# Weights and picked tables loaded behind the chunks of the first tile, and a second table picked for the first pair of tiles

### What does this kernel compute?

```python
e = jnp.stack([tbl_0[ids[:, 0]], ..., tbl_26[ids[:, 26]]], axis=1)      # (2048, 27, 128)
inter = jnp.einsum('bfd,bgd->bfg', e, e)[:, triu_i, triu_j]             # (2048, 351)
h = jnp.concatenate([e.reshape(B, -1), inter, dense_ctx], axis=1)       # (2048, 3823)
h = jnp.maximum(h @ W_top1 + b_top1, 0.0)                               # W_top1 (3823, 512)
h = jnp.maximum(h @ W_top2 + b_top2, 0.0)                               # W_top2 (512, 256)
y = h @ W_top3
```

### What does the change do?

The pair 0 is added to `SECOND`, so table 0 is picked for tiles 0 and 1 too, and its two gathers are gone. Three pairs of weights are loaded at once; two more are issued after the transposes of each chunk of the first tile, and not, as before, four pairs ahead of ACT's split. Table 1 is loaded behind the pairs 3 and 4 and split after chunk 1, table 0 behind the pairs 7 and 8 and split after chunk 2 (before, in tile 1). The small loads come later. Of the hot parts of pair 0, two are made and multiplied in chunk 2, four in chunk 3 and two in chunk 4.

```diff
-SECOND = [1, 2, 4, 6]
+SECOND = [0, 1, 2, 4, 6]
...
-TABLE_AFTER = 7
-W_AHEAD = 4
+W_FIRST = 3
+TABLES_AFTER = {0: 1, 2: 0}
+TABLE_SPLITS = {1: 1, 2: 0}
...
 def hots_in(tile, q):
     if tile.t == 0:
-        pair, slots = 0, [2, 3, 4, 4]
+        pair, slots = 0, [2, 3, 3, 4]
...
             def load_weights(j):
-                if j >= W_AHEAD:
-                    sp.wait_ge(w_hi_ready, j - W_AHEAD + 1)
                 sp.dma_start(w_raw[:, 2 * j:2 * j + 2, :]...).then_inc(w_loaded[j], 16)
...
-            for j in range(W_PAIRS):
+            for j in range(W_FIRST):
                 load_weights(j)
-                if j == TABLE_AFTER:
-                    load_first_pick_ids()
-                    load_table(1)
+            for q in range(NQ):
+                sp.wait_ge(transposed, tile_of(0).chunks(q))
+                for j in range(W_FIRST + 2 * q, min(W_FIRST + 2 * q + 2, W_PAIRS)):
+                    load_weights(j)
+                if q in TABLES_AFTER:
+                    load_first_pick_ids(TABLES_AFTER[q])
+                    load_table(TABLES_AFTER[q])
+            sp.dma_start(dense_sb[:, :], dense[:, :]).then_inc(dense_loaded, 16)
+            sp.wait_ge(transposed, tile_of(1).chunks(1))
             sp.dma_start(b2_sb[:, :], b2.partition_broadcast(P)).then_inc(small_loaded, 16)
             sp.dma_start(w3_sb[:, :], w3.partition_broadcast(P)).then_inc(small_loaded, 16)
-            sp.dma_start(dense_sb[:, :], dense[:, :]).then_inc(dense_loaded, 16)
...
-            load_table(0)
             sp.dma_start(side_ids_sb[:, :], side_ids[:, :]).then_inc(side_ids_loaded, 16)
...
# in both split loops (ACT and DVE)
-                        if q == 2:
-                            split_table(1)
+                        if q in TABLE_SPLITS:
+                            split_table(TABLE_SPLITS[q])
...
-                    if n == 1 and q == 3:
-                        split_table(0)
```

More of the change, by code:

```diff
@@ L298, in load_weights, with load_first_pick_ids @@
                              ).then_inc(w_loaded[j], 16)
-            def load_first_pick_ids():
-                sp.dma_start(pick_ids_sb[1][:, :], pick_ids[1, 0].partition_broadcast(P)).then_inc(pick_ids_loaded[1], 16)
+            def load_first_pick_ids(k):
+                sp.dma_start(pick_ids_sb[k][:, :], pick_ids[k, 0].partition_broadcast(P)).then_inc(pick_ids_loaded[k], 16)
             def load_table(k):
```

### What does the profiler show before the change?

The page is one execution under the profiler, slowest core; times in us unless marked ns, Lnnn a source line. Parts: engine busy times, 40 slices in busy tenths (PEclk is TensorE's granted clock), DMA queues, the critical chain, the costliest instruction groups (busy, mean ns, idle before and its releaser), DMA issues.

```text
span 531.0 us, 17298 instructions
## 1 busy us (share of the span) xinstructions
PE 504.1 (95%) x6440; PEld 413.3 (78%) x6440; DVE 265.5 (50%) x525; ACT 120.8 (23%) x217; POOL 381.8 (72%) x408
## 2 busy tenths in 40 slices
PE   0688999999999999999999999999999999999996
PEld 0476887888878888888888788788887888878774
DVE  2786854546363463536544452534636255354523
ACT  4974311211112111121211111121112112111111
POOL 6777777777777777777777777777777777777700
PEclk9989999999999999999999999999999999999999
DMA  8896222122222223222222213222122222222200
GB/s 265 245 281 192 53 66 64 52 59 56 64 58 54 57 57 72 60 56 54 63 57 56 58 52 77 58 53 60 52 67 58 53 58 53 56 57 54 57 12 2
DMA packets 26050, 39.50 MB, mean 74 GB/s; under 512 B 8151, under 2 KB 19294, under 8 KB 25966
## 3 DMA queue, kind: packets, MB, share of 16 engines
q0 software_dynamic: 12832, 26.31, 18.9%
q1 hardware_dynamic: 11550, 10.65, 6.7%
q10 hardware_dynamic: 1584, 1.44, 1.4%
HBM read 38.36 MB, written 0.01 MB: 72 GB/s over the span
## 4 chain that ended last, share of the span: by engine, by line
PE 76%; POOL 15%; issue 5%; DMA 2%; DVE 1%; ACT 0%; POOLq 0%; DVEq 0%
PE acc L699 17%; PE acc L703 17%; PE acc L700 17%; POOL rows L363 15%; PE trans L695 8%; PE gram L768 8%; DMA rows<-table,ids_sb 2%; PE picks L718 2%; PE picks L717 2%; PE misc L700 1%; PE misc L699 1%; PE misc L703 1%; PE misc L807 1%; PE misc L785 1%; DVE prod L581 0%
## 5 line engine op out<-in xcount | busy, mean ns | idle before, releaser
L363 POOL DMA_INDIRECT rows<-table,ids_sb x401 | 381.0, 950 | 123.2 <-issue 120.4
L699 PE MATMUL acc<-w_hi,emb_hi 128*128 128x512 f32 x408 | 172.2, 422 | 0.0
L703 PE MATMUL acc<-w_hi,emb_lo 128*128 128x512 f32 x408 | 162.2, 398 | 0.0
L700 PE MATMUL acc<-w_lo,emb_hi 128*128 128x512 f32 x408 | 161.8, 397 | 0.0
L561 DVE TENSOR_TENSOR emb_lo<-trans,emb_hi 128x512 fp32r<-128x512 f32 (+2 forms) x112 | 71.8, 641 | 179.9 <-ACT emb_hi L413 179.8
L413 ACT CAST emb_hi<-trans 128x512 fp32r<-128x512 f32 (+2 forms) x112 | 61.5, 549 | 333.6 <-PE trans L695 329.9
L703 PEld LDWEIGHTS acc<-w_hi,emb_lo 128*128 128x128 f32 x408 | 77.3, 189 | 19.1
L700 PEld LDWEIGHTS acc<-w_lo,emb_hi 128*128 128x128 f32 x408 | 77.6, 190 | 13.6
L699 PEld LDWEIGHTS acc<-w_hi,emb_hi 128*128 128x128 f32 x408 | 77.6, 190 | 13.6
L695 PE MATMUL trans<-ident,rows 128*128 128x128 f32 x401 | 65.9, 284 | 21.0 <-DMA rows<-table,ids_sb 20.8
L552 DVE COPY embT<-trans 128x512 f32<-128x512 f32 (+2 forms) x112 | 72.5, 648 | 9.8 <-PE trans L695 9.8
(11 more groups left out here) (72 smaller groups left out, 341.4 us busy)
## 6 DMA issues: line engine op xcount, KB each, us to landing
side_rows<-table SPq DMA_DIRECT2D x896, 0.5 KB
w_raw<-weights SPq DMA_DIRECT2D x16, 512.0 KB, 5.4
rows<-table,ids_sb POOLq DMA_INDIRECT x401, 2.5
pick_ids_sb<-pick_ids ACTq DMA_DIRECT2D x11, 128.0 KB, 3.8
table_raw<-picked SPq DMA_DIRECT2D x2, 512.0 KB, 7.3
ids_sb<-ids SPq DMA_DIRECT2D x1, 195.0 KB, 2.5
pick_ids_sb<-pick_ids SPq DMA_DIRECT2D x1, 128.0 KB
b_sb<-b SPq DMA_DIRECT2D x1, 128.0 KB, 4.9
```

What stands on the lines that cost most here:

```text
L363: nc.gpsimd.indirect_dma_start(rows[:, f, :], None, tables[f], bass.IndirectOffsetOnAxis(ap=ids_sb[:, tile.t * GATHERS + f:tile.t * GATHER ...
L699: nc.tensor.matmul(into, hi, weight_hi, start=first, stop=False)
L700: nc.tensor.matmul(into, hi, weight_lo, start=False, stop=False)
L703: return nc.tensor.matmul(into, lo, weight_hi, start=False, stop=final)
```

### How long did it take before?

| | before |
|---|---|
| median of 3 runs | 533.27 us (532.84 to 534.17) |
| profiled execution, its time | 532.8 us |
| its span in the profile | 531.0 us |
| PE busy | 504.1 us (95%) |
| POOL busy | 381.8 us (72%), 401 gathers |
| DVE busy | 265.5 us (50%) |
| ACT busy | 120.8 us (23%) |
| chain that ended last, by engine | PE 76%, POOL 15%, issue 5%, DMA 2% |

### What was predicted before the run?

PE and POOL were taken to bound the kernel together: 3 to 4 us idle less 1.6 us work gives PE about 2 us, POOL 2.5; after imperfect balance, 1.8 us off 533.3 makes 531.5 us, range 529.3 to 534.8.

### What happened to the run time?

Run time went up by 0.81%.

The changed kernel takes 538.15 us (median of 6 runs, 536.58 to 538.63) against 533.65 us of the kernel before in the same rounds (532.63 to 534.18). The ratio is 1.0081, with a 95% interval of 1.0063 to 1.0099: about 4.3 us slower. The profiled execution took 538.5 us, with a span of 536.7 us (before: 531.0).

The account below looks back on a forecast made before the run.

Parts of the forecast that it names:

- Two engines full from 48 us on, and both bounds meeting at the end: From about 48 us PE and POOL are both full; last gathers land just when PE wants them, so both must move.
- the 2.5 forecast: On POOL, two gathers fewer, issued 1.25 us apart, bring the last gather 2.5 us earlier.
- 1.6 us more work for PE: On PE, 16 added matmuls of 256 columns cost 1.9 us, less two transposes of 0.15 us each: 1.6 us.
- Shorter flights of the gathers, by loads paced by the chunks: At start-up, pacing loads by chunks and holding back small loads shortens gather flights; one took 7.4 us, the last 2.5.
- 3 to 4 us of idle time gone: In the start-up, PE loses 3 to 4 us of idle time, where it waited 2.6 and 3.85 us for first-tile gathers.
- loads issued only one chunk ahead make ACT late: Among the first chunks, each split's second pair is issued one chunk ahead, so ACT starts some chunks later; no size given.
- four hot parts through two buffers make PE and DVE take turns: In chunk 3, four hot parts go through two buffers, so PE and DVE take turns for about a microsecond.
- The later of the two bounds counts: At the end, PE about 2 us and POOL 2.5 us earlier; the later counts, less some tenths for imperfect balance.
- The rival: Start-up DMA stays full, ACT waits for late pairs, no idle goes; new work plus 1 us waits: 536 us; slower: 0.16.

### Why was the prediction wrong?

It forecast 531.5 us, 1.8 us faster; the change is 4.3 us slower. The main cause: **the kernel before had about 2 us of room on PE, held there by POOL's gathers, and the loads tied to the chunks use this room up, so that the added matmuls and waits of PE count, while the two gathers saved are worth nothing.** The number that shows it: 16 extra matmuls cost 0.3 us in the kernel before and 2.8 us in a kernel with tied loads (the loads of the change, the picks of before), which by itself was no slower than the kernel before (ratios 1.0000, or 1.0009 with the early table splits). By one profile each, they took 2.4 us out of PE's idle time in the first and 0.4 in the second.

- **Two engines full from 48 us on, and both bounds meeting at the end: right for the kernel before.** POOL was 15% of its chain, and PE waited 0.7 us for a gather near 501 us. After, POOL's last gather is issued 1.5 us earlier, not the 2.5 forecast, and nothing waits for it.
- **1.6 us more work for PE: not refuted.** The busy time grew by 2.9 us, but between profiles of kernels with the same matmuls it differs by up to 2.0. Where PE has no room, 16 matmuls cost 2.8 us (1.4 to 4.2), and their bare 1.9 lies within.
- **Shorter flights of the gathers, by loads paced by the chunks: half right.** PE's waits for gathers fell from 20.1 to 16.4 us in the first 90. One got worse: table 1 now goes beside the gathers of chunk 1, and PE waited 6.5 us for them and transposed them 2.0 us later than before. With the weights loaded as before and table 1 issued at 10.7 us, it did so 2.2 us later, so the load of this table is the likely reason. The Trainium skill, "DMA: Bandwidth & Descriptors", section "Queues, rings and completion order", says that a DMA engine takes turns between the queues that have work for it. The trace agrees in so far as a gather issued at 11.7 us beside those loads was 5.8 us in flight, where a late one of the kernel before took 2.5.
- **3 to 4 us of idle time gone: this is the step that failed.** PE's idle time grew by 2.8 us, from 26.9 to 29.7. In the first 90 us 3.7 us of waits for gathers went, and 7.8 us of waits for DVE came: 5.0 for hot parts, 1.8 for the low half of a chunk, 1.0 for the last weights. The prediction named both mechanisms (loads issued only one chunk ahead make ACT late, four hot parts through two buffers make PE and DVE take turns) and priced the first at nothing and the second at a microsecond. The turns cost about half of one (a wait of 0.42 us). What it missed is that ACT and DVE work in order: a table landing at 33.0 us holds up a chunk transposed at 26.7 us and hot parts of the other table. It put nothing, too, on the last weights of the first tile: PE waited 1.0 to 1.6 us for them in each kernel with both tables picked, and 0.3 at most in the others. That the last chunk then has one gathered feature and not two, and so wants them earlier, is argued and was not tried.
- **The later of the two bounds counts: right, but the two were taken as level.** In the kernel before PE waited for gathers at 47.4 and at 501 us, 2.1 us in all. That is room in which PE may be later for nothing, and beyond which it counts. In numbers of the runs: tied loads alone, with the early table splits, 0.5 us (interval from 0.3 us faster to 1.2 slower); 16 matmuls on top, 2.8 us; the rest of real picks, 1.0 us. The sum is 4.3 us. This split is by differences of ratios; the last two are uncertain by about 1.5 us each, so the last may be nothing.
- **Not the main cause.** Table 0's late landing looks like it in the trace, as the longest new wait (4.6 us). With the table loaded one chunk earlier and the wait for its landing gone, the kernel still took 537.7 us: PE waited 2.8 us there for hot parts that stood behind the splits. With its split one chunk later it took 538.7 us, as weights landed late instead. With two more pairs of weights loaded ahead it took 540.2 us, with less waiting than the change (21.9 us against 24.2) but a lower clock. Nor is the clock the main cause of the 4.3 us: its mean was 0.9953 in the runs of the change and 0.9958 to 0.9971 in those of the kernel before timed beside the experiments, which by an estimate (the difference times the span) is 0.3 to 1.0 us.
- **The rival** of the prediction (no idle time goes, new work and about 1 us of waits come: 536 us) was nearer. It too took the start to cost only what it adds.

With the weights loaded as before and both tables picked, the kernel took 534.0 us, 1.3 us more than before: two gathers saved bring nothing there either. How the 1.3 us divide between 1.6 us of work, 1.2 us of waiting for the last weights and the room was not tried.

### What carries over to other kernels?

When two engines bound a kernel together, saving on one brings nothing until the other is saved too, and an engine that still waits for the other now and then has room that hides losses. So price a change in two parts, by what each bound becomes, and test the room cheaply: add a known amount of work to one engine and see how much of it comes out in the time.

A load triggered by the consumer's progress has one chunk of time to land. In a queue of an engine that works in order, everything behind the wait is late, whether it needs the load or not; the longest wait in the trace names the place, and moving this one load may only hand the wait to the next.

Count PE's waits and its busy time apart before a slower kernel is explained by its waits: the slowest kernel here waited less than the change.

### What did the runs show of the hardware that was not expected?

The granted clock of PE in the first tile differs from kernel to kernel where the waits look alike. All of these had loads tied to the chunks. PE waited 2.8 to 3.2 us ahead of its first picks, and from 34 to 41 us the granted clock averaged 0.76 with table 0 loaded one chunk earlier and both tables picked, 0.76 with the matmuls of table 1 doubled, and 1.00 with table 1 picked once. In the first of them the twelve matmuls of 512 columns behind that wait took 4.4 us from the first start to the next matmul, where at 2.4 GHz they take 2.8. So the clock may be a part of the 2.8 us that sixteen matmuls cost when doubled there, where their 1.9 us of work start 0.12 us apart. In the kernel before the clock was no better with them (0.52 from 28 to 34 us), and they cost 0.3 us. With two more pairs of weights loaded ahead it was low twice: while PE waited 4.2 us for the transposes at 24.5 us and behind them, and again from the first picks at 36.5 us on, for which PE had waited 2.9; the mean over the run was 0.990, where the change had 0.997. What decides when the clock falls was not tried.
